# A router on negated logits, and the last result folded in column halves on two row halves

**Profiler page.** One profiled execution on the slowest core, in us unless ns is written; L12 is line 12 of the kernel. 1 busy time (PEld: TensorE's weight loads), 2 busy tenths in 40 slices (PEclk: granted clock), 3 DMA queues, 4 the chain that ended last, 5 costly groups with the idle time before them and its releaser, 6 DMA issues.

```text
span 93.5 us, 2465 instructions; the slowest of 8 cores (92.6 to 93.5 us)
## 1 busy us (share of the span) xinstructions
PE 85.0 (91%) x1044; PEld 57.8 (62%) x1044; DVE 42.1 (45%) x100; ACT 41.9 (45%) x93; POOL 36.7 (39%) x57
## 2 busy tenths in 40 slices
PE   5997787999999969899999999999989999999970
PEld 2334655879789859777778888753535363535420
DVE  0216457883679592044493080064522343225910
ACT  5220747704452664967537566603731272124020
POOL 3130095899700008998999980000400240012000
PEclk9999999999999999999999999999999999999999
DMA  1989999999700000000000000000000000000001
GB/s 33 192 224 320 261 262 291 371 372 308 266 28 0 0 0 0 7 0 7 0 7 4 7 4 7 0 0 7 0 0 0 0 4 0 7 0 0 0 0 28
DMA packets 3051, 7.05 MB, mean 75 GB/s; under 512 B 280, under 2 KB 1760, under 8 KB 2912
## 3 DMA queue, kind: packets, MB, share of 16 engines
q1 hardware_dynamic: 3040, 6.90, 24.9%
HBM read 6.83 MB, written 0.07 MB: 74 GB/s over the span
## 4 chain that ended last, share of the span: by engine, by line
PE 67%; DVE 13%; DMA 6%; ACT 5%; issue 2%; POOL 1%; SPq 1%; DVEq 0%
PE banks L508 11%; PE banks L459 9%; PE banks L533 7%; PE banks L445 7%; DMA wk<-wk_dram 6%; PE banks L473 5%; PE banks L407 4%; PE banks L684 4%; DVE maxima L898 3%; PE banks L518 3%; PE banks L667 2%; PE banks L656 2%; PE banks L620 2%; PE banks L485 1%; POOL ctx_lo L316 1%
## 5 line engine op out<-in xcount | busy, mean ns | idle before, releaser
L898 DVE TENSOR_REDUCE maxima<-banks 128x2 f32<-128x896 f32 (+2 forms) x16 | 15.3, 988 | 8.0 <-PE banks L473 8.0
L780 ACT ACTIVATE probs<-banks 128x1024 f32<-128x1024 f32 (+1 forms) x14 | 13.5, 963 | 7.6 <-PE banks L518 7.6
L407 PE MATMUL banks<-ident_b 128*128 128x512 bf16 x38 | 11.1, 382 | 0.0
L316 POOL TENSOR_TENSOR ctx_lo<-raw,ctx_hi 128x448 fp32r<-128x448 f32 (+2 forms) x6 | 6.0, 1020 | 8.9 <-ACT ctx_hi L718 8.9
L733 ACT ACTIVATE k_hi<-banks,const 128x448 fp32r<-128x448 f32 (+2 forms) x8 | 4.8, 596 | 9.7 <-PE banks L445 9.7
L533 PE MATMUL banks<-probs,v 128*17 128x64 f32 (+1 forms) x416 | 8.3, 220 | 0.3 <-ACT probs L780 0.3
L459 PE MATMUL banks<-w_hi,ctx_hi 128*128 128x256 f32 (+1 forms) x26 | 7.8, 300 | 0.6 <-DVE w_lo L920 0.6
L885 DVE SCALAR_TENSOR_TENSOR k_lo<-banks,const,k_hi 128x448 fp32r<-128x448 f32 (+2 forms) x8 | 5.1, 636 | 6.0 <-ACT k_hi L733 6.0
L533 PEld LDWEIGHTS banks<-probs,v 128*17 128x17 f32 (+1 forms) x416 | 6.1, 97 | 2.3 <-issue 1.3
L407 PE MATMUL banks<-warm 128*128 128x512 bf16 x19 | 6.6, 514 | 1.0 <-DVE warm L861 1.0
L459 PE MATMUL banks<-w_lo,ctx_hi 128*128 128x256 f32 (+1 forms) x26 | 7.3, 282 | 0.0
(11 more groups left out here) (174 smaller groups left out, 163.1 us busy)
## 6 DMA issues: line engine op xcount, KB each, us to landing
ew<-expert_w_dram SPq DMA_DIRECT2D x1, 2048.0 KB, 15.1
raw<-ctx_t_dram SPq DMA_DIRECT2D x2, 448.0 KB, 8.1
wo_pad<-wo_dram SPq DMA_DIRECT2D x1, 512.0 KB, 11.8
raw<-ctx_t_dram SPq DMA_DIRECT2D x1, 449.0 KB, 10.5
lqkv<-l_wqkv_dram SPq DMA_DIRECT2D x1, 384.0 KB, 10.9
raw<-ctx_t_dram SPq DMA_DIRECT2D x1, 256.0 KB, 4.3
wk<-wk_dram SPq DMA_DIRECT2D x1, 256.0 KB, 5.9
wq<-wq_dram SPq DMA_DIRECT2D x1, 256.0 KB, 6.3
```

The source lines that it names most:

```text
L316: pool.tensor_tensor(ctx_lo[:, e, c], raw_part(n)[1][:, e], ctx_hi[:, e, c].bitcast(F32), ALU.subtract).then_inc((lo0_ready, lo1_ready)[e], 1)
L407: pe.matmul(idle, what[:], what[:].unsqueeze(1).to_broadcast([P, 4, P]), start=True, stop=True)
L780: act.activation(probs[s % PR][0:r, :, 0:n].rearrange("p h t i q -> p h t (i q)"), s_bank[0:r, s % SC * 2:s % SC * 2 + 2, 0:n * HALF * NQ] ...
L898: dve.tensor_reduce(maxima[:, c, 2 * f:2 * f + 2, n], max_banks(c, n, f)[:, :, 0:width(n, real=True)], AX.X, ALU.max).then_inc(m_taken, 1)
```

**Old kernel.**

| what | value |
|---|---|
| time, median of 3 runs | 95.52 us (95.27 to 95.52) |
| the profiled execution: its own time | 95.33 us |
| its span, slowest core (core 6) | 93.5 us; all cores 92.6 to 93.5 us |
| granted TensorE clock, cores | 0.992 to 1.000 |
| TensorE busy | 85.0 us, 91% of the span |
| VectorE, ScalarE busy | 42.1 us and 41.9 us |
| chain that ended last, by engine | PE 67%, DVE 13%, DMA 6%, ACT 5% |
| the store of the result, issue to landing | 2.0 us |

**Reference program.**

```python
x = x + _L0_ffn_ref(_layernorm(x), router_w, router_b, expert_w, expert_b)

def _L0_ffn_ref(x, router_w, router_b, expert_w, expert_b):
    logits = jnp.einsum('bsd,ed->bse', x, router_w) + router_b
    probs = jax.nn.softmax(logits, axis=-1)
    weights = jnp.max(probs, axis=-1)          # the weight of the chosen expert
    top1 = jnp.argmax(probs, axis=-1)          # the first of equal ones
    y_all = jnp.einsum('bsd,eod->bseo', x, expert_w) + expert_b
    y = jnp.take_along_axis(y_all, top1[:, :, None, None], axis=2)[:, :, 0, :]
    return y * weights[:, :, None]
```

**Modification.** The router's weights are negated once by GpSimd, so that the logits come out negated; a minimum takes the place of the negated maximum and one instruction that of two for the hit mask. The exponential waits only for the minimum. The scaled expert weights are written before the unscaled ones. The filler matmuls ahead of the logits go from three to one. The fourth expert product goes from ScalarE to VectorE's sum. The fold writes columns 0 to 127 to rows 0 to 63 and columns 128 to 255 to rows 64 to 127, so the last addition has 128 rows of 128 columns, and two DMAs store the halves.

```diff
@@ buffers @@
-        last_part = over_raw(P, D)
...
+        rw_neg = sb("rw_neg", [P, DC, 2, E])
...
+        neg_l, lsum, lrec, lrec_s, first = (sb(n, [P, 1]) for n in ("neg_l", "lsum", "lrec", "lrec_s", "first"))
...
@@ -299,8 +300,9 @@
             sp.dma_start(eb[:], io["expert_b"]).then_inc(router_loaded, 16)
             sp.dma_start(ew[:].rearrange("p c n -> p (c n)"), io["expert_w"]).then_inc(experts_loaded, 16)
             sp.wait_ge(y_ready, 1)
-            sp.dma_start(io["out"], y[0:NQ]).then_inc(stored, 16)
-            sp.wait_ge(stored, 16)
+            for f in range(2):
+                sp.dma_start(io["out"][:, f * P:(f + 1) * P], y[f * NQ:(f + 1) * NQ, 0:P]).then_inc(stored, 16)
+            sp.wait_ge(stored, 2 * 16)
 
 
         @block.gpsimd
@@ -338,6 +340,7 @@
             pool.wait_ge(const_loaded, 16)
             pool.tensor_copy(ident_b[:], ident).then_inc(small_ready, 1)
             pool.tensor_copy(mask_b[:], const[:, C_MASK:C_FOLD]).then_inc(small_ready, 1)
+            pool.tensor_scalar(rw_neg[:], rw, -1.0, None, ALU.mult).then_inc(rw_ready, 1)
             pool.memset(qn[:], 0.0).then_inc(ones_set, 1)
             pool.memset(kn[:], 0.0).then_inc(ones_set, 1)
             pool.memset(v_one[:], 0.0).then_inc(ones_set, 1)
@@ -395,7 +398,11 @@
             pool.tensor_tensor(x1a[:], x1a[:], x1[:], ALU.add).then_inc(x1a_ready, 1)
             pool.wait_ge(means_ready, 3)
             pool.wait_ge(src_ready, 3)
-            pool.tensor_scalar(x2[:], x2c[:], mean_sum[:, 2:3], None, ALU.add).then_inc(x2_ready, 1)
+
+            for f in range(2):
+                tok = slice(f * NQ, (f + 1) * NQ)
+                pool.tensor_scalar(x2[tok, 0:P], x2c[tok, f * P:(f + 1) * P], mean_sum[tok, 2:3], None,
+                                   ALU.add).then_inc(x2y_ready, 1)
 
 
         @block.tensor
@@ -669,11 +676,12 @@
                 ins.then_inc(att_full, 1)
 
             turn_rows(3, x2c)
-            keep_clock(3)
+            keep_clock(1)
+            pe.wait_ge(rw_ready, 1)
             pe.wait_ge(ht_ready, 3)
             for e in range(DC):
                 for f, tok in enumerate(halves):
-                    ins = pe.matmul(logits_ps[tok, 0:E], h_t[:, e, :], rw[:, e, f, :],
+                    ins = pe.matmul(logits_ps[tok, 0:E], h_t[:, e, :], rw_neg[:, e, f, :],
                                     start=(e == 0), stop=(e == DC - 1))
             ins.then_inc(logits_full, 1)
 
@@ -689,12 +697,13 @@
                     pe.transpose(wgt_ps[0:E, 0:NQ], wgt[0:NQ, :], ident[0:NQ, 0:NQ]).then_inc(wgt_turned, 1)
             pe.wait_ge(wgt_t_ready, 1)
             pe.wait_ge(router_loaded, 16)
-            pe.matmul(fold_ps[0:NQ, 0:D], wgt_t[:], eb[:], start=True, stop=False)
             fold = const[:, C_FOLD:C_SHAPE]
+            for f, tok in enumerate(halves):
+                pe.matmul(fold_ps[tok, 0:P], wgt_t[:], eb[:, f * P:(f + 1) * P], start=True, stop=False)
             pe.wait_ge(acc_ready, 1)
-            pe.matmul(fold_ps[0:NQ, 0:D], fold, acc[:], start=False, stop=False)
-            pe.wait_ge(last_ready, 1)
-            pe.matmul(fold_ps[0:NQ, 0:D], fold, last_part[:], start=False, stop=True).then_inc(folded, 1)
+            for f, tok in enumerate(halves):
+                ins = pe.matmul(fold_ps[tok, 0:P], fold, acc[:, f * P:(f + 1) * P], start=False, stop=True)
+            ins.then_inc(folded, 1)
 
 
         @block.scalar
@@ -834,14 +843,9 @@
                 act.activation(ol_t[:], ot_ps[:, 0:P], ACT.Copy).then_inc(olt_ready, 1)
             token_scale(2, x2c, 1.0 / D, eps(0, P))
             act.wait_ge(negl_ready, 1)
-            act.activation(ex[:], lg[:], ACT.Exp, bias=neg_l[:], accum_out=lsum[:]).then_inc(ex_ready, 1)
+            act.activation(ex[:], lg[:], ACT.Exp, bias=neg_l[:], scale=-1.0, accum_out=lsum[:]).then_inc(ex_ready, 1)
             act.wait_ge(wgt_turned, 1)
             act.activation(wgt_t[:], wgt_ps[0:E, 0:NQ], ACT.Copy).then_inc(wgt_t_ready, 1)
-
-            act.wait_ge(wgts_ready, 1)
-            act.wait_ge(experts_full, EH)
-            act.activation(last_part[:], experts_ps[EH - 1][:, 0:D], ACT.Copy,
-                           scale=wgt_s[:, EH - 1:EH]).then_inc(last_ready, 1)
 
 
         @block.vector
@@ -1015,32 +1019,30 @@
             dve.wait_ge(scale_ready, 3)
 
             dve.wait_ge(logits_full, 1)
-            link(dve.scalar_tensor_tensor(lg[:], logits_ps[:, 0:E], scale[:, 2:3], rb[:], ALU.mult, ALU.add))
-            link(dve.tensor_reduce(neg_l[:], lg[:], AX.X, ALU.max, negate=True))
-            ins = dve.tensor_scalar(hit[:], lg[:], neg_l[:], 0.0, ALU.add, ALU.is_equal)
-            ins.then_inc(negl_ready, 1)
+            link(dve.scalar_tensor_tensor(lg[:], logits_ps[:, 0:E], scale[:, 2:3], rb[:], ALU.mult, ALU.subtract))
+            dve.tensor_reduce(neg_l[:], lg[:], AX.X, ALU.min).then_inc(negl_ready, 1)
             dve.wait_ge(negl_ready, 1)
-            link(dve.tensor_tensor(hit[:], hit[:], const[:, C_RANK:C_MASK], ALU.mult))
+            link(dve.scalar_tensor_tensor(hit[:], lg[:], neg_l[:], const[:, C_RANK:C_MASK], ALU.is_equal, ALU.mult))
             link(dve.tensor_reduce(first[:], hit[:], AX.X, ALU.max))
             dve.wait_ge(ex_ready, 1)
             link(dve.reciprocal(lrec[:], lsum[:]))
+            link(dve.tensor_scalar(lrec_s[:], lrec[:], scale[:, 2:3], None, ALU.mult))
+            dve.tensor_scalar(wgt_s[:], hit[:], first[:], lrec_s[:], ALU.is_equal, ALU.mult).then_inc(wgts_ready, 1)
             dve.tensor_scalar(wgt[:], hit[:], first[:], lrec[:], ALU.is_equal, ALU.mult).then_inc(wgt_ready, 1)
-            dve.wait_ge(wgt_ready, 1)
-            dve.tensor_scalar(wgt_s[:], wgt[:], scale[:, 2:3], None, ALU.mult).then_inc(wgts_ready, 1)
             dve.wait_ge(wgts_ready, 1)
-            for e in range(EH - 1):
+            for e in range(EH):
                 dve.wait_ge(experts_full, e + 1)
                 src, w = experts_ps[e][:, 0:D], wgt_s[:, e:e + 1]
                 if e == 0:
                     ins = dve.tensor_scalar(acc[:], src, w, None, ALU.mult)
                 else:
                     ins = dve.scalar_tensor_tensor(acc[:], src, w, acc[:], ALU.mult, ALU.add)
-                if e < EH - 2:
+                if e < EH - 1:
                     link(ins)
             ins.then_inc(acc_ready, 1)
-            dve.wait_ge(x2_ready, 1)
+            dve.wait_ge(x2y_ready, 2)
             dve.wait_ge(folded, 1)
-            dve.tensor_tensor(y[0:NQ], fold_ps[0:NQ, 0:D], x2[0:NQ], ALU.add).then_inc(y_ready, 1)
+            dve.tensor_tensor(y[:, 0:P], fold_ps[:, 0:P], x2[:, 0:P], ALU.add).then_inc(y_ready, 1)
 
 
 def kernel(**inputs):
```

More of the change, by code:

```diff
@@ L205, in perceiver @@
         ol_rec, ol_n, ol_t = sb("ol_rec", [P, HC]), sb("ol_n", [P, HC, DH]), sb("ol_t", [P, P])
+        rw_neg = sb("rw_neg", [P, DC, 2, E])
         lg, ex, hit = (sb(n, [P, E]) for n in ("lg", "ex", "hit"))
-        neg_l, lsum, lrec, first = (sb(n, [P, 1]) for n in ("neg_l", "lsum", "lrec", "first"))
+        neg_l, lsum, lrec, lrec_s, first = (sb(n, [P, 1]) for n in ("neg_l", "lsum", "lrec", "lrec_s", "first"))
         wgt, wgt_s = sb("wgt", [P, E]), sb("wgt_s", [P, E])
@@ L244, in perceiver @@
         src_ready, h_full, ht_ready = sem("src_ready"), sem("h_full"), sem("ht_ready")
-        ss_ready, eps_ready, scale_ready, a_scaled, a_ready, x1a_ready, x2_ready = (
-            sem(n) for n in ("ss_ready", "eps_ready", "scale_ready", "a_scaled", "a_ready", "x1a_ready", "x2_ready"))
+        ss_ready, eps_ready, scale_ready, a_scaled, a_ready, x1a_ready, rw_ready = (
+            sem(n) for n in ("ss_ready", "eps_ready", "scale_ready", "a_scaled", "a_ready", "x1a_ready", "rw_ready"))
         means_ready = sem("means_ready")
@@ L255, in perceiver @@
             sem(n) for n in ("logits_full", "negl_ready", "ex_ready", "wgt_ready", "wgt_turned", "wgt_t_ready"))
-        experts_full, wgts_ready, acc_ready, last_ready, folded, stored = (
-            sem(n) for n in ("experts_full", "wgts_ready", "acc_ready", "last_ready", "folded", "stored"))
+        experts_full, wgts_ready, acc_ready, x2y_ready, folded, stored = (
+            sem(n) for n in ("experts_full", "wgts_ready", "acc_ready", "x2y_ready", "folded", "stored"))
         y_ready = sem("y_ready")
```

**Effect.** The edit hardly moved the run time (-0.42%).

The changed kernel takes 95.06 us, the median of 7 runs (94.86 to 95.22), against 95.46 us of the kernel before in 7 runs (95.27 to 95.61). The ratio is 0.9958 with a 95% interval of 0.9944 to 0.9972, so it is 0.4 us faster. That is clear of noise, and 95.06 us is within 0.01 us of the forecast.

A forecast was written before the change was run, and what follows sets the result against it. TensorE was taken to bound the last 10 us up to the fourth expert product, then one thread to the store. Terms: -0.9 us (0.3 of it the fillers') + 0.45 for the second store, about -0.45, so 95.05 us, range 94.7 to 95.5.

The forecast's parts named there:

- Path: Last 10 us: TensorE bounds up to the fourth expert product, VectorE's first three end sooner, and the fourth waits for TensorE.
- Fillers: Ahead of the logits: with one filler they start at about 84.5 instead of 84.79, moving TensorE's work forward by 0.3 us.
- Router: VectorE's chain ahead of its expert products: shortening it gives nothing by itself, as the fourth product waits for TensorE.
- Fold: After the fourth product: one fold in two halves side by side, 0.4 to 0.5 us, ending at 89.85 instead of 90.57.
- Addition: Final residual addition ahead of the store: 128 columns instead of 256, 0.29 us instead of 0.42.
- Second store: End of the kernel: two DMAs issued one after the other by one queue give back 0.4 to 0.5 us.
- Clock: Granted TensorE clock with one filler: stays at least 0.99 on every core.

**Why the prediction was right, and which step missed.**

The cause of the 0.4 us gain is that the stretch from the start of TensorE's fourth expert product to the store became shorter by 0.6 us and the logits start 0.2 us earlier, while the second store gave 0.47 us back. The distances are medians over the eight cores, and "the copy" is VectorE's last copy of turned rows, which the logits wait for; the traces place 0.33 us of the gain, and the timed runs have 0.40 (0.27 to 0.53).

The forecast, 95.05 us against 95.06 measured, was right in direction and size, and the mechanism it named is the one that the traces show. That it came within 0.01 us is luck. It started from 95.52 us, where seven runs of the kernel before gave 95.46; it rounded its own terms of 0.72 and 0.13 us up to 0.9; and its term for the fillers was too large while the one for the fold was too small. Of its steps one missed, the start of the logits.

- **Path.** Said: VectorE's products end early and the fourth waits for TensorE. Held: VectorE sat idle for 0.50 us ahead of it, and for 0.26 us still with the old router put back in the changed kernel.
- **Fillers, said 0.3 us, as the logits would start when the copy had landed (84.5 against its end at 84.43, 0.07 us).** This step missed. They start 0.15 us after the copy's end, and the gain is 0.20 us; with three fillers put back alone the logits started 0.21 us later and all behind them moved by that. The reason lies in the next step.
- **Router, said to give nothing by itself.** Its shorter chain indeed gives nothing, as only idle time of VectorE grew (0.26 to 0.50 us). But the forecast put the rest of the router's edit at nothing too, and it isn't free: with the old router put back in the changed kernel, the logits start 0.35 us after the start of the copy instead of 0.44, 0.06 us after its end. So of the 0.29 us that the fillers' edit frees (0.64 to 0.35) the new router takes 0.09. It adds one semaphore wait on TensorE ahead of the logits and reads another operand there; which of the two costs the 0.09 us stays open.
- **Fold, said 0.42 us (an end at 89.85 instead of 90.57, less the fillers' 0.3).** Measured 0.48 us: the distance from the fourth expert product to the last addition went from 2.77 to 2.29. Moving only the fourth product to VectorE, in the kernel before, gave 0.28 of it, since its fold no longer stood behind another one (it started 0.06 us after the product instead of 0.41), and the whole kernel gained 0.26 us (ratio 0.9973, 0.9957 to 0.9989). The two halves side by side gave the other 0.20: 0.44 us instead of 0.65 for the fold, inside the 0.4 to 0.5 forecast.
- **Addition, said 0.13 us.** Measured 0.13: 0.29 instead of 0.42.
- **Second store, said 0.4 to 0.5 us back.** Measured 0.47; in the kernel before, two stores alone cost 0.50 us (ratio 1.0052, 1.0034 to 1.0070).
- **Clock, said to stay.** It was 0.990 to 1.000 on the cores of the profiled execution and 0.987 at the lowest in the seven timed runs, and from the logits to the fourth product it took the same 3.12 us before and after.

Added up another way, the column halves, which need the second store, save 0.20 + 0.13 us and cost 0.47: by the traces they lose. With them undone in the changed kernel the distance from the copy to the end of the span was 0.14 us shorter, in every core (8.90 to 8.96 us against 9.01 to 9.11). The timed runs don't show it: that kernel took 95.07 us, ratio 0.9945 (0.9925 to 0.9965), and the changed kernel's interval overlaps. So the gain comes from moving the fourth product and dropping two fillers; the prediction named each term but didn't set these against each other. A kernel without the column halves and with the old router, which by these readings would be the faster one, wasn't run.

**What to carry to other kernels.**

At the end of this kernel a second store on the same queue cost 0.47 us, most of the 0.65 us that its issue adds (1.19 us for two, 0.54 for one), so a split of the last result has to save more than that ahead of it. When the work after a join is a chain on one engine, look at what is queued there ahead of the last piece: the join became 0.28 us shorter by folding one summed operand instead of two, with no less to add up. And a chain that has idle time at its end isn't worth shortening by itself, while an edit on the path's own side of it, here one wait and one operand ahead of the logits, can cost something: 0.09 us.

**What the runs showed of the hardware.**

- A store issued as one DMA over a view of the output whose outermost dimension is 2 took 3.68 us to the end of the span, against 2.42 for 64 plain rows in one DMA and 2.89 for two DMAs of 64 half rows. It doesn't tell what a single DMA of half rows on all engines would take. Its DMA share stood at 0.13 to 0.14, where 2 of 16 engines would be 0.125, and it had 14 packets under 512 B fewer than the store of plain rows.
- Two float32 folds of 128 columns that write different 64 rows took 0.44 us together, one of 256 columns into 64 rows 0.65 us: as many columns go through in both cases (four records of 128, two of 256), so the halves overlap, but they don't halve the time.
- TensorE started on a fresh operand 0.06 us after its writer's end in one kernel and 0.11 us (the matmul 0.15) in another, which differed there in one long-satisfied wait and one operand; the two weren't told apart.
